# Quantised self-attention: row maximum as a running minimum, odd heads evacuated on ScalarE, masked copies with one input

**Profiler page.** The page is one execution under the profiler, slowest core; times in us unless marked ns, Lnnn a source line. Parts: engine busy times, 40 slices in busy tenths (PEclk is TensorE's granted clock), DMA queues, the critical chain, the costliest instruction groups (busy, mean ns, idle before and its releaser), DMA issues.

```text
span 1452.0 us, 28740 instructions
## 1 busy us (share of the span) xinstructions
PE 1186.2 (82%) x10519; PEld 791.6 (55%) x10519; DVE 1005.8 (69%) x1631; ACT 820.7 (57%) x1576; POOL 606.3 (42%) x772
## 2 busy tenths in 40 slices
PE   5899999999899986777777767677756777699998
PEld 4666666666577653454555545455444444346665
DVE  3677788877322247999999999999959788622211
ACT  3566677766421247888888878888834444321110
POOL 1233243333100006888888888888723323200000
PEclk8999999999999998999999999999965555589999
DMA  8200001100000100000000000000000000000000
GB/s 222 97 1 2 2 16 59 46 1 1 1 1 0 58 1 1 2 0 0 0 0 0 1 1 0 0 0 0 0 1 1 1 1 1 0 0 15 15 14 15
DMA packets 17951, 20.93 MB, mean 14 GB/s; under 512 B 2067, under 2 KB 16341, under 8 KB 17621
## 3 DMA queue, kind: packets, MB, share of 16 engines
q1 hardware_dynamic: 17877, 19.88, 4.4%
HBM read 15.68 MB, written 4.19 MB: 14 GB/s over the span
## 4 chain that ended last, share of the span: by engine, by line
PE 54%; DVE 19%; issue 14%; ACT 7%; POOL 3%; POOLq 3%; DVEq 1%; DMA 0%; ACTq 0%
PE TP L546 9%; DVE nmx L1364 8%; PE MP L643 8%; PE SP L794 8%; PE MP L557 5%; PE MP L574 4%; PE SP L664 4%; PE SP L713 4%; PE MP L504 3%; PE SP L524 3%; POOLq L388 2%; ACT ET L942 2%; POOL E L389 2%; DVE ET L1376 2%; PE SP L692 2%
## 5 line engine op out<-in xcount | busy, mean ns | idle before, releaser
L1364 DVE TENSOR_REDUCE nmx<-SP 128x1 f32<-128x1024 f32 x256 | 311.8, 1218 | 14.3 <-PE SP L713 13.7
L996 ACT ACTIVATE hT<-SP,nms,sim_scale 128x1024 f32<-128x1024 f32 x256 | 308.2, 1204 | 12.1
L389 POOL TENSOR_SCALAR E<-hT,rfac 128x1024 f16<-128x1024 f32 x256 | 286.4, 1119 | 43.5 <-issue 43.5
L713 PE MATMUL SP<-kq,ET 128*128 128x512 bf16 x512 | 167.9, 413 | 98.6 <-ACT hT L996 94.3
L723 PEld LDWEIGHTS TP<-ident,E 128*128 128x128 f16 x2048 | 141.7, 104 | 97.6 <-POOL E L389 58.3
L723 PE MATMUL TP<-ident,E 128*128 128x128 f16 x2048 | 170.7, 231 | 16.0 <-POOL E L389 15.2
L1376 DVE TENSOR_SCALAR ET<-TP 128x1024 bf16<-128x1024 f16 x256 | 173.8, 679 | 1.8 <-PE TP L723 1.6
L942 ACT ACTIVATE ET<-TP 77x512 f32<-77x512 f32 x192 | 108.6, 590 | 89.2 <-PE TP L546 89.2
L348 POOL TENSOR_TENSOR E<-E,rec 128x1232 f32<-128x1232 f32 x32 | 72.0, 2251 | 169.7 <-DVE rec L1155 102.2
L348 POOL TENSOR_TENSOR hT<-hT,rec 128x1232 f32<-128x1232 f32 x32 | 72.3, 2260 | 168.0 <-DVE rec L1155 110.6
L557 PE MATMUL MP<-ET,VC 77*32 77x128 f32 (+1 forms) x1792 | 101.1, 286 | 29.5 <-ACT ET L942 16.7
(11 more groups left out here) (199 smaller groups left out, 2122.0 us busy)
## 6 DMA issues: line engine op xcount, KB each, us to landing
X<-in_x SPq DMA_DIRECT2D x4, 512.0 KB, 7.6
big<-in_L_xattn_W SPq DMA_DIRECT2D x2, 1024.0 KB, 11.8
scratch<-AT SPq DMA_DIRECT2D x4, 512.0 KB, 2.8
A<-scratch SPq DMA_DIRECT2D x2, 1024.0 KB, 5.4
big<-in_L_xattn_ff_w SPq DMA_DIRECT2D x1, 2048.0 KB, 7.5
out<-X SPq DMA_DIRECT2D x4, 512.0 KB, 2.9
w_L_xattn_ff_w<-in_L_xattn_ff_w SPq DMA_DIRECT2D x1, 1024.0 KB, 8.9
hT<-in_L_xattn_Wk SPq DMA_DIRECT2D x3, 256.0 KB, 6.8
```

The lines of the kernel that those rows point to most:

```text
L389: g.tensor_scalar(RN[:, i, :], EX[:, i, :], rfac[:, i:i + 1], HROUND, ALU.mult, ALU.add).then_inc(signal("sa_rn"), 1)
L713: mm = pe.matmul(SP[:, 2 * (h % 2) + c, :], QM[:, h, :], KT1[:, h // HH, b * S + c * 512:b * S + (c + 1) * 512], start=True, stop=True)
L996: s.activation(EX[:, h % SAB, :], SP[:, 2 * (h % 2):2 * (h % 2) + 2, :].rearrange("p a n -> p (a n)"), ACT.Exp, bias=nms[:, h % 2:h % 2 + ...
L1364: v.tensor_reduce(nmx[:, h % 2:h % 2 + 1], SP[:, 2 * (h % 2):2 * (h % 2) + 2, :].rearrange("p a n -> p (a n)"), AX, ALU.max, negate=True). ...
```

**Old kernel.**

- time, median of 3 runs: 1452.7 us (1452.59 to 1455.1)
- the profiled execution: its time, its span: 1453.98 us, 1452.0 us
- busy over the span: PE, DVE, ACT, POOL: 82%, 69%, 57%, 42%
- the same from 800 to 900 us, in the self-attention: 73.35, 96.47, 81.37, 82.77 us of 100
- granted TensorE clock from 800 to 900 us: 0.93

**Reference program.**

```python
def _fq(x, delta, zp, n_bits):
    xi = _round_ste(x / delta) + zp
    xq = jnp.clip(xi, 0.0, 2.0 ** n_bits - 1.0)
    return (xq - zp) * delta

def _attn(x, ctx, wq, wk, wv, wo, bo, dq, dk, dv, dw):
    ...
    sim = jnp.einsum('bhid,bhjd->bhij', _fq(q, dq, 128.0, 8), _fq(k, dk, 128.0, 8)) * SCALE
    attn = jax.nn.softmax(sim, axis=-1)
    out = jnp.einsum('bhij,bhjd->bhid', _fq(attn, dw, 0.0, 8), _fq(v, dv, 128.0, 8))
    out = out.transpose(0, 2, 1, 3).reshape(b, n, D)
    return out @ wo + bo

h1 = _ln(x, ln1_g, ln1_b)
x = _attn(h1, h1, a1_wq, a1_wk, a1_wv, a1_wo, a1_bo, d_q1, d_k1, d_v1, d_w1) + x
```

**Patch.** The maximum becomes one VectorE instruction that multiplies the scores by minus the scale, in place in PSUM, and keeps their running minimum; the scaling instruction on ScalarE goes. The clipped evacuation of every odd head goes from VectorE to ScalarE, as a Relu that gives 255 minus the clipped value; TensorE makes good for it with eight more products of a constant -255 per odd head, and the sign is put into the rows of the output weights. The masked copies on GpSimd become two instructions with a scalar for each pair of heads, in an unrolled loop. The statistics on VectorE are spread over three heads. A few constants are set up at the start.

```diff
+EVA = (1, 3, 5, 7)
...
+            g.memset(neg255[:], -255.0).then_inc(signal("cst"), 1)
+            g.memset(cst1279[:], HROUND + 255.0).then_inc(signal("cst"), 1)
...
             def sa_mask(t, pair):
-                h, half = 2 * pair, 2 * pair // HH
-                g.tensor_tensor(QM[:, h:h + 2, :], QT1[:, half, bass.ds(t * P, P)].unsqueeze(1).broadcast_to((P, 2, P)),
-                                head_of16[:, h % HH:h % HH + 2].unsqueeze(2).broadcast_to((P, 2, P)), ALU.mult).then_inc(signal("sa_qm"), 1)
+                for h in (2 * pair, 2 * pair + 1):
+                    mm = g.tensor_scalar(QM[:, h, :], QT1[:, h // HH, t * P:(t + 1) * P], head_of[:, h % HH:h % HH + 1], 1.0, ALU.mult, ALU.mult)
+                mm.then_inc(signal("sa_qm"), 1)
...
-            with pool.Fori(1, T - 1) as t:
-                sa_tile(t, False)
-            sa_tile(T - 1, True)
+            for t in range(1, T):
+                sa_tile(t, t == T - 1)
...
+            def evacuations(h):
+                on_act = h % HH in EVA
+                own = [u for u in range(H) if (u % HH in EVA) == on_act]
+                return "sa_pta" if on_act else "sa_pt", own.index(h), len(own)
...
+            def sa_evacuated(t, h):
+                if h < 0:
+                    t, h = t - 1, h + H
+                if isinstance(t, int) and t < 0:
+                    return
+                name, before, of = evacuations(h)
+                pe.wait_ge(signal(name), t * of + before + 1)
+
             def sa_transposes(t, h):
                 k = t * H + h
                 pe.wait_ge(signal("sa_rn"), k + 1)
-                if not (isinstance(t, int) and k < 2):
-                    pe.wait_ge(signal("sa_pt"), k - 1)
+                sa_evacuated(t, h - 2)
...
             def sa_values(b, t, h):
-                pe.wait_ge(signal("sa_pt"), t * H + h + 1)
+                sa_evacuated(t, h)
                 if h == 0:
                     pe.wait_ge(signal("sa_on"), t)
+                on_act = h % HH in EVA
                 for c in range(TB):
-                    mm = pe.matmul(MP[:, 0, h * HD:(h + 1) * HD], PT[:, h % 2, c * P:(c + 1) * P],
-                                   V1[:, b * TB + c, h * HD:(h + 1) * HD], start=c == 0, stop=c == TB - 1)
+                    v = V1[:, b * TB + c, h * HD:(h + 1) * HD]
+                    mm = pe.matmul(MP[:, 0, h * HD:(h + 1) * HD], PT[:, h % 2, c * P:(c + 1) * P], v, start=c == 0,
+                                   stop=c == TB - 1 and not on_act)
+                    if on_act:
+                        mm = pe.matmul(MP[:, 0, h * HD:(h + 1) * HD], neg255[:], v, start=False, stop=c == TB - 1)
...
             def sa_exponentials(t, h):
                 act.wait_ge(signal("sa_max"), k + 1)
-                s.activation(nms[:, i:i + 1], nmx[:, i:i + 1], ACT.Copy, scale=sim_scale[:, 0:1]).then_inc(signal("sa_nms"), 1)
-                act.wait_ge(signal("sa_nms"), k + 1)
...
-                s.activation(EX[:, h % SAB, :], SP[:, 2 * (h % 2):2 * (h % 2) + 2, :].rearrange("p a n -> p (a n)"), ACT.Exp,
-                             bias=nms[:, h % 2:h % 2 + 1], scale=sim_scale[:, 0:1],
+                s.activation(EX[:, h % SAB, :], SP[:, 2 * i:2 * i + 2, :].rearrange("p a n -> p (a n)"), ACT.Exp,
+                             bias=nms[:, i:i + 1], scale=-1.0,
                              accum_out=rsum[:, h % SAB:h % SAB + 1]).then_inc(signal("sa_exp"), 1)
+
+            def sa_evacuate(t, h):
+                if h < 0:
+                    t, h = t - 1, h + H
+                if isinstance(t, int) and t < 0 or h % HH not in EVA:
+                    return
+                k = t * H + h
+                act.wait_ge(signal("sa_tp"), k + 1)
+                if not (isinstance(t, int) and k < 2):
+                    act.wait_ge(signal("sa_pv"), k - 1)
+                s.activation(PT[:, h % 2, :], TP16[h % 2], ACT.Relu, scale=-1.0, bias=cst1279[:]).then_inc(signal("sa_pta"), 1)
...
                 for h in range(H):
                     if h == 4:
...
                     sa_exponentials(t, h)
+                    sa_evacuate(t, h - 3)
...
+            v.tensor_scalar(W["L3_xattn_a1_wo"][:], W["L3_xattn_a1_wo"][:], wo_sign[:], None, ALU.mult).then_inc(signal("wo_sign"), 1)
...
             def sa_max(t, h):
                 dve.wait_ge(signal("sa_sp"), t * H + h + 1)
-                v.tensor_reduce(nmx[:, h % 2:h % 2 + 1], SP[:, 2 * (h % 2):2 * (h % 2) + 2, :].rearrange("p a n -> p (a n)"), AX,
-                                ALU.max, negate=True).then_inc(signal("sa_max"), 1)
+                s = SP[:, 2 * (h % 2):2 * (h % 2) + 2, :].rearrange("p a n -> p (a n)")
+                v.tensor_scalar(s, s, nsim_scale[:, 0:1], None, ALU.mult, ALU.min, accum_out=nms[:, h % 2:h % 2 + 1]).then_inc(signal("sa_max"), 1)
...
             def sa_evacuate(t, h):
                 k = t * H + h
+                if h % HH in EVA:
+                    return
...
             def sa_tile(t, first):
                 for h in range(H):
+                    if h > 12 and not first:
+                        dve.wait_ge(signal(("sa_x", "sa_bst", "sa_mvt")[h - 13]), t)
                     sa_max(t, h)
...
-                        if h == 14:
-                            sa_statistics(t - 1, 0)
+                        if h > 12:
+                            sa_statistics(t - 1, h - 13)
```

More of the change, by code:

```diff
@@ L86, in program @@
         sim_scale = sb("sim_scale", [P, 2])
+        nsim_scale = sb("nsim_scale", [P, 2])
         out_scale = sb("out_scale", [P, 2])
@@ L95, in program @@
         parity = sb("parity", [P, 2])
+        wo_sign = sb("wo_sign", [P, 1])
+        neg255 = sb("neg255", [P, P], BF16)
+        cst1279 = sb("cst1279", [P, 1])
         cst = sb("cst", [P, T + 1])
@@ L168, in program @@
         RN = e_all[:, 0:SAB * S // 2].bitcast(F16).rearrange("p (i n) -> p i n", i=SAB)
-        nmx = sb("nmx", [P, 2])
         nms = sb("nms", [P, 2])
@@ L325, in _ @@
             g.memset(ones16[:], 1.0).then_inc(signal("cst"), 1)
+            g.memset(neg255[:], -255.0).then_inc(signal("cst"), 1)
+            g.memset(cst1279[:], HROUND + 255.0).then_inc(signal("cst"), 1)
             g.memset(VC[:], 0.0).then_inc(signal("cst"), 1)
             g.memset(VC16[:], 0.0).then_inc(signal("cst"), 1)
-            pool.wait_ge(signal("cst"), 5)
+            pool.wait_ge(signal("cst"), 7)
             pool.wait_ge(signal("css"), B)
@@ L704, in _ @@
             pe.wait_ge(signal("a_q"), 6 * NCH)
+            pe.wait_ge(signal("wo_sign"), 1)
             def sa_scores(b, t, h):
@@ L820, in _ @@
                 s.activation(cnT[:, k, :], MP[:, 1, k * B * M:(k + 1) * B * M], ACT.Copy, scale=col("L0_xattn_g_c", k)).then_inc(signal("cT"), 1)
-            act.wait_ge(signal("cst"), 5)
+            act.wait_ge(signal("cst"), 7)
             def evacuate_keys(i):
@@ L1011, in _ @@
                 sa_exponentials(0, h)
+                sa_evacuate(0, h - 3)
             with act.Fori(1, T) as t:
@@ L1018, in _ @@
                     sa_exponentials(t, h)
+                    sa_evacuate(t, h - 3)
+            for h in range(H - 3, H):
+                sa_evacuate(T - 1, h)
             sa_output(T - 1)
@@ L1048, in _ @@
             link(v.tensor_copy(head_of16[:], head_of[:]))
+            link(v.tensor_copy(wo_sign[:], head_of[:, EVA[0]:EVA[0] + 1]))
+            for h in EVA[1:]:
+                link(v.tensor_tensor(wo_sign[:], wo_sign[:], head_of[:, h:h + 1], ALU.add))
+            link(v.tensor_scalar(wo_sign[:], wo_sign[:], -2.0, 1.0, ALU.mult, ALU.add))
             link(v.tensor_reduce(parity[:], head_of[:].rearrange("p (i e) -> p e i", e=2), AX, ALU.add))
@@ L1101, in other_layers @@
                 link(v.tensor_scalar(sim_scale[:], tmp2[:], SCALE, None, ALU.mult))
+                link(v.tensor_scalar(nsim_scale[:], tmp2[:], -SCALE, None, ALU.mult))
                 link(v.tensor_tensor(out_scale[:], delta[:, 2:8:4], delta[:, 3:8:4], ALU.mult))
@@ L1359, in _ @@
             dve_chunks(qkv_chunk)
+            dve.wait_ge(s_in["w3"], 16 * len(WEIGHTS[13:]))
+            v.tensor_scalar(W["L3_xattn_a1_wo"][:], W["L3_xattn_a1_wo"][:], wo_sign[:], None, ALU.mult).then_inc(signal("wo_sign"), 1)
             dve.wait_ge(signal("a_q"), 6 * NCH)
@@ L1381, in sa_residual, with sa_statistics @@
                 v.tensor_tensor(row(X, t), MP[:, 1, 0:D], row(X, t), ALU.add).then_inc(signal("sa_x"), 1)
-            def sa_statistics(t, i):
-                statistics(t, i, 1)
+            def sa_statistics(t, step):
+                if step == 0:
+                    v.bn_stats(bst[:, 0, :], row(X, t)).then_inc(signal("sa_bst"), 1)
+                elif step == 1:
+                    v.bn_aggr(mvt[:, 0, :], bst[:, 0, :]).then_inc(signal("sa_mvt"), 1)
+                else:
+                    v.tensor_copy(row(mv[1], t), mvt[:, 0, :]).then_inc(signal("mv1"), 1)
             def sa_tile(t, first):
                 for h in range(H):
```

(6 more changed lines are left out.)

**Estimate beforehand.** It took a self-attention chain through ScalarE's moved evacuation to bound the kernel: terms summing to 5.2 us per two heads against 3.96, times 128 pairs, 159 us more, so 1612 us, range 1555 to 1665.

**Effect.** The edit cost 7.7% of the run time.

The changed kernel takes 1565.61 us (median of 4 runs, 1564.68 to 1566.69) against 1453.9 us before (median of 4 runs): a ratio of 1.0766, 95% interval 1.0747 to 1.0785, so 111.7 us more. The profiled execution took 1566.69 us, with a span of 1564.8 us.

What follows compares the result with a forecast made beforehand.

Steps and rivals of the forecast that it cites:

- A loop over two score buffers is as tight as VectorE's work: Self-attention before the change: scores of head k+2 wait for head k's exponential, 3.78 us per two heads; VectorE nearly full.
- TensorE comes to the value products of an odd head ahead of the scores of the next even one, and has to wait there: Self-attention, TensorE in order: value products of head e-3 need ScalarE's evacuation and stand before scores of head e+2.
- The rival: TensorE reaches those value products too late to be held; VectorE sets the pace, about 1420 us; chance of faster 0.10.
- the ring: Self-attention chain: exponential(e), evacuation(e-3), values(e-3), scores(e+2), maximum(e+2), exponential(e+2); 5.2 us per two heads.
- The terms of the sum: Exponential 1.29, evacuation 1.1, values 0.70, scores to maximum 0.70, maximum 1.22, some 0.3 less scaling: 5.2 us against 3.96.
- The value products: Term for TensorE's value products in the chain: twice the 0.35 us of eight products, 0.70 us.
- the exponential with its sum: Term for ScalarE's exponential and its sum in the chain: 1.29 us.
- The evacuation itself: Term for the evacuation moved to ScalarE, 1,024 PSUM columns: estimated at 1.1 us.
- read-out and handovers less the scaling: Term for an accumulator read and about five handovers of 0.05 to 0.1, some 0.3 us less the scaling saved.
- No term for TensorE's clock: The chain's sum for two heads, 5.2 us, held nothing for a lower TensorE clock.
- Pairs to total: Self-attention stage, 256 heads: 128 pairs x 1.24 us = 159 us more.
- The copies on GpSimd and the setup do not matter beside this: GpSimd's masked copies and the few setup instructions should not matter beside the 159 us.

**Why the prediction was right.**

The time was forecast at 1612 us (1555 to 1665) and slower; it came out at 1565.61 us, 7.7% over 1453.9 us. The main cause of the loss is the place of the new ScalarE evacuation in a chain that runs from one exponential to the one two heads later, and the runs show it: with that evacuation alone moved in the old kernel it took 1607.93 us, with everything else of the change but without it 1452.55 us, with all of the change but the value products one head later on TensorE 1448.14 us, and with all of it but the evacuation ahead of the exponential on ScalarE 1444.5 us. TensorE's lower clock, which came with the waiting, added a smaller part, about 19 us by the estimate below.

- *A loop over two score buffers is as tight as VectorE's work.* Right in what it was used for: VectorE, about 96% busy before, lost half of its evacuations, and the kernel still slowed down, because what was added went into the loop. From 800 to 900 us VectorE's busy time fell from 96.47 to 71.52 us. Before the change, though, the maximum in that loop started with no idle time ahead of it on VectorE: VectorE set the pace, and the loop stood close behind.
- *TensorE comes to the value products of an odd head ahead of the scores of the next even one, and has to wait there.* Right: these products waited 154.8 us for ScalarE between 600 and 1100 us. The rival, that TensorE would come so late that nothing waits (about 1420 us), did not happen; and where the order was altered so that the ring was cut, the kernel took 1448.14 and 1444.5 us. The trace of the faster of the two shows GpSimd, not VectorE, without room, at about 1.96 us a head; that this sets the pace was not tried.
- *The terms of the sum.* The mechanism was right; the size was too large, by 5.2 us a pair against 4.85 measured (twice 400 us / 165 heads). In one pair of the changed kernel's timeline, from 900.01 to 904.79 us, the chain measures 1.11 exponential, 1.10 evacuation, 0.06 handover, 0.39 value products, 0.65 scores to maximum, 1.47 maximum to exponential, together 4.78. Two terms were mis-sized. The value products were put at twice the 0.35 us of eight, 0.70; sixteen of them hold TensorE only from 902.28 to 902.67, 0.39 us: they start about 0.025 us apart, and the 0.35 contains the 0.17 us of the last product, which overlaps with the next work. And the exponential with its sum was put at 1.29 us, but the evacuation started 1.11 us after the exponential, before the sum's read-out had ended. The evacuation itself, estimated at 1.1, took 1.105. The named terms add up to 5.01; the 0.19 that the 5.2 has beyond them, for read-out and handovers less the scaling, is not worked out.
- *No term for TensorE's clock.* The sum put a lower clock at nothing, without a reason. At full clock a pair took 4.70 us, at half clock 5.15 (851.50 to 856.20 and 953.26 to 958.41 us); against 4.85 on average the clock thus added about 0.15 us a pair, 128 x 0.15 = 19 us in all. That is an estimate, and by it the chain at full clock would have given about 1453 + 128 x (4.70 - 3.96) = 1548 us, a few us below the range that was forecast. By that estimate it is in part luck that the time landed inside: a term that the prediction left out made up for some of the two that were too large.
- *Pairs to total.* 128 x (4.85 - 3.96) = 114 us, against the 111.7 us measured.
- *The copies on GpSimd and the setup do not matter beside this.* Right for the time: maximum, masked copies and statistics together, without the evacuation, gave 0.17% less time (interval 0.07 to 0.26), and outside the stage every engine's busy time stayed within 4 us. But the copies did not become cheaper: two with one input take 2 x 375 ns where one with two inputs took 612 ns. With the chain cut, GpSimd has no room left, so there they may cost; that was not tried.

TensorE's granted clock in the stage fell from 0.93 to 0.82, that is, it spent more time at the lower of its two levels (1.2 instead of 2.4 GHz), in a stage where TensorE waited up to 2.2 us at a time for evacuations. The Trainium skill, "TensorE: Matmul & The Clock Gate", section "What's actually happening", says that the array runs at half rate after idling. The traces are in line with that: with the value products one head later and the same number of products, the longest wait of TensorE's matmuls for another engine was 1.1 us and the granted clock 1.00, both from 600 to 1000 us.

**What to carry to other kernels.**

Moving work from a full engine (here VectorE, 96% busy) to one with room (ScalarE, 81%) can lose time if its new place in that engine's list is inside the chain that returns to the full engine; write down the chain in program order for both engines before adding up busy times. Where a moved instruction must be waited for by an in-order engine, put the work that waits behind the work that feeds the loop: here one head of delay, or one swap of two lines, turned 1565.6 us into 1448.1 or 1444.5 us. If every engine has idle time after a change, look for the ring of waits, not for the dearest instruction.

**What the runs showed of the hardware.**

- On GpSimd a masked copy of 128 x 128 bfloat16 with one tensor input and a scalar per partition took 375 ns, one of 128 x 256 with two tensor inputs 612 ns: two of the first (750 ns) cost more than one of the second. By an estimate, much of a small one is a fixed cost: 128 x 1024 in the one-input form (float32 to float16) took 1122 ns, so 896 more columns took 747 ns, 0.83 ns each, which leaves about 0.27 us of the 375 ns. The Trainium skill, "GPSIMD Engine Reference", section "4.1 Engine selection", has two-input operations on GpSimd about twice as slow as on VectorE and one-input ones roughly at line rate. No run here has VectorE make these copies; on GpSimd itself, for copies this small, fewer instructions counted for more than fewer inputs.
- A multiplication with a running minimum, in place in PSUM over 128 x 1024 float32, took 1290 ns on VectorE, the plain maximum 1218 ns; its accumulator read (142 ns) ran beside the following reciprocal.
- Evacuating 128 x 1024 float16 from PSUM to bfloat16 with a one-sided clip took 1105 ns on ScalarE (Relu with a scale and a bias) and 681 ns on VectorE (an addition and a minimum).
- The same chain of work took 4.70 us a pair of heads at TensorE's full clock and 5.15 us at half; TensorE's two score products took 0.60 us at the one level (at 906.12 us of the kernel before) and 1.01 us at the other (at 897.57 us of the changed kernel).
